# Down projection of a gated feed-forward: three blocks of 128 tokens per group instead of four of 96

## The chip, the cores and the metric

The kernel runs on one core of one Trainium2 chip. The metric is the device time of one execution in microseconds (us), as the median over several runs; lower is better. The core has a matrix engine (TensorE, PE in the profile, its weight loads shown apart as PEld), a vector engine (VectorE, DVE), a scalar engine (ScalarE, ACT), GpSimd (POOL) and a queue engine for transfers (SyncE, SP).

## The reference, cut to what matters

The model has two layers over 32 images of 96 positions (64 image patches and 32 text tokens) with 256 features. The change touches the last piece alone, the gated feed-forward of the second layer, which is added to the residual `h`:

```python
def _L1_ffn_ref(x, w_gate, w_up, w_down):          # x = _layernorm(h): (32, 96, 256)
    SCALE = 1.0 / 127.0                             # w_*: integers, dequantised with SCALE
    gate = jnp.einsum('bsd,hd->bsh', x, wg)         # HIDDEN = 768
    up = jnp.einsum('bsd,hd->bsh', x, wu)
    h = jax.nn.silu(gate) * up
    return jnp.einsum('bsh,dh->bsd', h, wd)         # (32, 96, 256)
...
h = h + _L1_ffn_ref(_layernorm(h, axis=-1), L1_ffn_w_gate, L1_ffn_w_up, L1_ffn_w_down)
return h
```

All values are float32.

## The kernel before, in words

The kernel is one program of several blocks run one after the other (embedding, attention, attention and gating, experts, wave attention, final feed-forward). In each block every engine has its own instruction stream, and semaphores connect them. The 32 images are worked on in G = 8 groups of GB = 4 images, so a group is 384 tokens (GT = 384, T = 96 positions for each image). The residual `h` lies in SBUF with the position on the partition: 96 partitions, and in each the groups, the images and the 256 features.

The last block (lines 2296 to 2396) is the feed-forward. Its weights are already in SBUF, and its input `hnT` too, with the features on the partition. For one group:

- `up(i, s)` on TensorE (lines 2306 to 2315) computes, for each of the KF = 6 chunks of 128 hidden features, a gate bank and an up bank of 128 x 384 in PSUM. Each takes two matmuls (KD = 2) with 384 moving columns. So `up` fills 12 banks a group; they go round the ring `ru` of four banks (banks 0 to 3), and a bank may be refilled only when it has been drained.
- `gates(g)` on ScalarE (line 2349) takes each gate bank through SiLU into `sg`, which has two buffers.
- `mul(i, s)` on VectorE (line 2365) multiplies `sg` with the up bank and writes `hid`, hidden features on the partition, two buffers of six chunks of 384 tokens. It drains the up bank and counts `hid_ready`.
- `down(i, s)` on TensorE (lines 2317 to 2330) waits for all six chunks. For each image it sums six matmuls: the stationary operand is 96 token columns of `hid`, the moving operand is `wd`, 256 columns. Two images share a PSUM bank, so a group fills two banks of the ring `rd` (banks 4 to 7), each with 12 matmuls, and there are 24 matmuls in all.
- `add(i, s)` on VectorE (line 2376) adds a bank of 96 x 512 to the rows of `h`, two instructions for a group, and then counts `rows_ready`. SyncE (line 2395) sends the group's rows to the output.

Nothing plans the order: it is written out. TensorE's is up(0), then up(g+1), down(g) for g = 0 to 5, at the end up(7), down(6), down(7). VectorE's is mul(0), then mul(g+1), add(g), at the end mul(7), add(6), add(7). A float32 matmul appears as two MATMUL and two LDWEIGHTS instructions in the profile, so that the 24 matmuls of a `down` are 48 records.

Of the kernel before, what the change touches and what calls it, by code (L numbers as in the profile page):

```python
# [17 lines left out]
ALU = mybir.AluOpType  # L18
# [3 lines left out]
P = 128  # L22
B = 32
T = 96
IMG = 64
TXT = 32
D = 256
KD = D // P
GB = 4
G = B // GB  # L30
GT = GB * T
# [16 lines left out]
KF = FFN // P  # L48
# [77 lines left out]
def program(nc, a, out):  # L126
    top = ExitStack()
    with top:
# [10 lines left out]
        def ring(first, n, per_group, gap=None, late=2, groups=G):  # L139
            ids = range(first, first + n)  # L140
            r = Ring([banks[i] for i in ids], [filled[i] for i in ids], [drained[i] for i in ids],
                     [count[i] for i in ids], per_group, gap, late, groups)
            for i, c in zip(ids, r.end()):
                count[i] = c
            return r
# [3 lines left out]
        h = big.take([T, G, GB, D])  # L149
# [150 lines left out]
        with block:  # L300
            @block.sync
            def _(sp):
                sp.dma_start(wpT, a["wpT"]).then_inc(wp_loaded, 16)
                sp.dma_start(patches[:, 0], a["patches"][0]).then_inc(x_loaded[0], 16)
                for dst, src in ((posb, "pos2"), (tokb, "tokb"), (ident, "ident"), (gb, "gb")):
                    sp.dma_start(dst, a[src]).then_inc(const_ready, 16)
                sp.dma_start(h[IMG:T].rearrange("p g b d -> p (g b) d"), a["txt"]).then_inc(const_ready, 16)
                sp.dma_start(patches[:, 1], a["patches"][1]).then_inc(x_loaded[1], 16)
                with sp.Fori(1, G // 2) as i:
                    for s in range(2):  # L310

                        sp.wait_ge(filled[1], 2 * i + s - 1)
                        sp.dma_start(patches[:, s], a["patches"][2 * i + s]).then_inc(x_loaded[s], 16)
                for n in w:
                    sp.dma_start(w[n], a[n]).then_inc(w1_loaded, 16)
                sp.wait_ge(w1_loaded, 16 * len(w))
# [1190 lines left out]
        start = route.take([T, E])  # L1507
# [253 lines left out]
        wd = late.take([P, KF, D])  # L1761
# [532 lines left out]


        fin = Space(arena, late.at, ARENA)
        hid = fin.take([P, 2, KF, GT])
        sg = fin.take([P, 2, GT])
        hid_ready, rows_ready = sem("hid_ready"), sem("rows_ready")
        ru = ring(0, 4, 2 * KF)  # L2300
        rd = ring(4, 4, 4, groups=G // 2)
        block = nc.Block()
        with block:
            @block.tensor
            def _(pe):
                def up(i, s):
                    g = 2 * i + s
                    for c in range(KF):
                        for j, w_ in enumerate((wg, wu)):
                            m = 2 * c + j  # L2310
                            ru.wait_free(pe, g, m)
                            for k in range(KD):
                                last = nc.tensor.matmul(ru.bank(m)[:, 0:GT], w_[:, k, c * P:(c + 1) * P], hnT[:, k, g, :],  # L2313
                                                        start=(k == 0), stop=(k == KD - 1))
                            ru.fill(last, m)

                def down(i, s):
                    g = 2 * i + s
                    pe.wait_ge(hid_ready, KF * g + KF)
                    for j in range(2):  # L2320
                        m = 2 * (s % 2) + j
                        gg = i + s // 2
                        rd.wait_free(pe, gg, m)
                        for bb in range(2):
                            b = 2 * j + bb
                            for c in range(KF):
                                last = nc.tensor.matmul(rd.bank(m)[0:T, bb * D:(bb + 1) * D],  # L2327
                                                        hid[:, s % 2, c, b * T:(b + 1) * T], wd[:, c, :],
                                                        start=(c == 0), stop=(c == KF - 1))
                        rd.fill(last, m)  # L2330

                up(0, 0)
                with pe.Fori(0, G // 2 - 1) as i:
                    for s in range(2):
                        up(i, s + 1)
                        down(i, s)
                up(G // 2 - 1, 1)
                down(G // 2 - 1, 0)
                down(G // 2 - 1, 1)

            @block.scalar
            def _(act):
                def gates(g):
                    for c in range(KF):
                        m = 2 * c
                        ru.wait_filled(act, g, m)
                        if not (isinstance(g, int) and g == 0 and c < 2):
                            act.wait_ge(hid_ready, KF * g + c - 1)
                        ru.drain(nc.scalar.activation(sg[:, c % 2, :], ru.bank(m)[:, 0:GT], ACT.Silu), m)

                gates(0)
                with act.Fori(1, G) as g:
                    gates(g)

            @block.vector
            def _(v):
                def mul(i, s):
                    g = 2 * i + s
                    if not (isinstance(i, int) and i == 0 and s < 2):
                        rd.wait_filled(v, i + s // 2 - 1, 2 * (s % 2) + 1)  # L2360
                    for c in range(KF):
                        m = 2 * c + 1
                        v.wait_ge(ru.drained[(m - 1) % 4], ru.before(g, m - 1) + 1)
                        ru.wait_filled(v, g, m)
                        ru.drain(nc.vector.tensor_tensor(hid[:, s % 2, c, :], sg[:, c % 2, :], ru.bank(m)[:, 0:GT],
                                                         ALU.mult), m)
                        v.wait_ge(ru.drained[m % 4], ru.before(g, m) + 1)
                        v.sem_inc(hid_ready, 1)

                def add(i, s):  # L2370
                    g = 2 * i + s
                    for j in range(2):
                        m = 2 * s + j
                        rd.wait_filled(v, i, m)
                        rows = h[:, g, 2 * j:2 * j + 2, :]
                        rd.drain(nc.vector.tensor_tensor(rows, rows, rd.bank(m)[0:T, :].rearrange("p (b d) -> p b d", b=2),  # L2376
                                                         ALU.add), m)
                    for j in range(2):
                        v.wait_ge(rd.drained[2 * s + j], rd.before(i, 2 * s + j) + 1)
                    v.sem_inc(rows_ready, 1)  # L2380

                mul(0, 0)
                with v.Fori(0, G // 2 - 1) as i:
                    for s in range(2):
                        mul(i, s + 1)
                        add(i, s)
                mul(G // 2 - 1, 1)
                add(G // 2 - 1, 0)
                add(G // 2 - 1, 1)

            @block.sync
            def _(sp):
                with sp.Fori(0, G) as g:
                    sp.wait_ge(rows_ready, g + 1)
                    sp.dma_start(out[:, bass.ds(GB * g, GB), :], h[:, g]).then_inc(out_stored, 16)
                sp.wait_ge(out_stored, 16 * G)
# [95 lines left out]
```

## Time and profile before

| what | value |
|---|---|
| median of 3 runs | 1969.21 us (1963.9 to 1969.49) |
| profiled execution, its own time | 1957.91 us |
| span of that execution in the trace | 1956.1 us |
| last block, from its first matmul (1742.88 us) to the end of the span | 213.22 us |
| TensorE busy in the whole span | 1642.8 us (84%) |
| VectorE / ScalarE / GpSimd busy in the whole span | 805.4 / 853.0 / 677.5 us |
| mean granted TensorE clock | 0.898 of full |

The profiled execution is one more execution beside the three of the median. Busy shares are means over blocks with different limits; the change touches only the last block, so the rows below are mostly from it. "Idle before" is the time that an engine sat idle just ahead of a group of instructions, and what follows the arrow is what ended it. MATMUL durations run from entry to result and overlap; the pace of the engine is read from the distance of starts.

### The profile page before, as it was taken

How to read it: one execution, taken by the hardware profiler on the slowest of the kernel's cores; microseconds unless marked ns; L12 is line 12 of the kernel's file. 1: busy time of each engine (PE TensorE's matmuls, PEld its weight loads, DVE VectorE, ACT ScalarE, POOL GpSimd, SP SyncE). 2: the span in 40 equal slices, each digit the busy share in tenths (PEclk: the TensorE clock that was granted, in tenths of full speed). 3: DMA queues.
4: the chain of work that ended last, by engine and by line, in shares of the span. 5: the costliest groups of instructions: out<-in, count | busy, mean ns of one | idle time of the engine just before them, and what ended most of it. 6: DMA issues, size and time to landing. Idle time of an engine off the chain costs nothing. (4 is left out here: it accounts for less than half of the span.)

```text
span 1956.1 us, 37660 instructions
## 1 busy us (share of the span) xinstructions
PE 1642.8 (84%) x11488; PEld 1207.7 (62%) x11489; DVE 805.4 (41%) x2123; ACT 853.0 (44%) x3258; POOL 677.5 (35%) x766
## 2 busy tenths in 40 slices
PE   7479999999968877877329999999936888769999
PEld 6346666666646665656229999999914454446666
DVE  6645666666535555555310000000045666521111
ACT  1147777777737656665014444444332333211110
POOL 3545665666524455555311111111035342300000
PEclk9689999999978888887559999999967898779999
DMA  5322222222100001020334544555381111000000
GB/s 182 137 66 62 57 59 59 58 57 61 45 20 14 26 24 67 27 72 17 111 134 174 186 175 180 186 185 180 101 218 33 34 39 33 8 17 9 16 16 25
DMA packets 79607, 154.96 MB, mean 79 GB/s; under 512 B 27136, under 2 KB 62272, under 8 KB 71056
## 3 DMA queue, kind: packets, MB, share of 16 engines
q1 hardware_dynamic: 69600, 137.38, 22.3%
q0 software_dynamic: 7760, 13.54, 2.2%
q10 hardware_dynamic: 2176, 3.15, 0.4%
q8 instruction: 39, 0.64, 0.2%
q14 instruction: 32, 0.26, 0.1%
HBM read 101.42 MB, written 17.98 MB: 61 GB/s over the span
## 5 line engine op out<-in xcount | busy, mean ns | idle before, releaser
L1621 PE MATMUL bank<-arena 128*128 128x128 f32 x1760 | 206.7, 276 | 0.0
L1621 PEld LDWEIGHTS bank<-arena 128*128 128x128 f32 x1760 | 202.2, 193 | 0.1
L1633 PE MATMUL bank<-arena 128*128 x880 | 198.9, 379 | 0.0
L1407 ACT ACTIVATE arena<-bank,arena 96x96 f32<-96x96 f32 x512 | 164.4, 352 | 61.9 <-DVE arena L1165 49.2
L420 ACT ACTIVATE arena<-bank,arena 96x96 f32<-96x96 f32 x512 | 164.8, 336 | 54.4 <-DVE arena L411 52.9
L766 POOL TENSOR_TENSOR arena<-arena 128x384 f32<-128x384 f32 x128 | 127.2, 999 | 169.0 <-PE bank L544 102.5
L1704 DVE TENSOR_TENSOR arena<-bank,arena 128x256 f32<-128x256 f32 x55 | 23.4, 425 | 392.1 <-PE bank L1633 392.1
L1589 POOL DMA_INDIRECT arena<-norm_rows,arena x55 | 52.4, 953 | 356.5 <-DMA arena<-token_list 354.8
L1633 PEld LDWEIGHTS bank<-arena 128*128 128x128 f32 x880 | 163.1, 190 | 19.9
L1738 ACT ACTIVATE arena<-bank,arena 128x128 f32<-128x128 f32 x440 | 125.7, 368 | 91.3 <-PE bank L1621 91.3
L1345 POOL TENSOR_TENSOR arena<-arena 96x384 f32<-96x384 f32 x128 | 104.7, 827 | 127.8 <-DVE arena L1169 125.9
L673 DVE TENSOR_TENSOR arena<-bank,arena 128x384 f32<-128x384 f32 x256 | 129.4, 547 | 18.4 <-PE bank L516 15.6
L2313 PE MATMUL bank<-arena 128*128 (+1 forms) x384 | 126.9, 492 | 4.0 <-PEq L1991 4.0
L1035 PE MATMUL bank<-arena 96*96 96x96 f32 x512 | 76.0, 278 | 57.8 <-DVE arena L1174 42.9
L1724 ACT ACTIVATE arena<-bank,arena 128x128 f32<-128x128 f32 x110 | 44.5, 455 | 180.5 <-PE bank L1607 180.5
L411 DVE TENSOR_REDUCE arena<-bank 96x4 f32<-96x384 f32 x128 | 65.2, 548 | 126.5 <-PE bank L544 123.0
L516 PE MATMUL bank<-arena 128*128 128x384 f32 x256 | 114.0, 529 | 0.6 <-ACTq L797 0.6
L432 POOL TENSOR_TENSOR arena<-arena 96x384 f32<-96x384 f32 x128 | 105.9, 837 | 23.9 <-DVE arena L427 23.1
L1407 ACT ACTIVATION_READ_ACCUMULATOR arena<-bank,arena 96x1 f32 x512 | 111.6, 218 | 0.0
L1035 PEld LDWEIGHTS bank<-arena 96*96 96x96 f32 x512 | 54.0, 142 | 88.1 <-issue 34.8
L2313 PEld LDWEIGHTS bank<-arena 128*128 128x128 f32 x384 | 73.8, 193 | 54.7 <-issue 6.0
L420 ACT ACTIVATION_READ_ACCUMULATOR arena<-bank,arena 96x1 f32 x512 | 103.6, 202 | 0.0
(227 smaller groups left out, 3060.7 us busy)
## 6 DMA issues: line engine op xcount, KB each, us to landing
arena<-in_W1b SPq DMA_DIRECT2D x55, 1028.0 KB, 4.7
arena<-arena SPq DMA_DIRECT2D x512, 48.0 KB, 2.0
arena<-in_W SPq DMA_DIRECT2D x8, 1024.0 KB, 5.6
expert_rows<-arena SPq DMA_DIRECT2D x55, 128.0 KB, 1.7
arena<-in_patches SPq DMA_DIRECT2D x8, 768.0 KB, 4.3
arena<-arena SPq DMA_DIRECT2D x16, 384.0 KB, 2.9
arena<-arena ACTq DMA_DIRECT2D x8, 384.0 KB, 2.9
norm_rows<-arena SPq DMA_DIRECT2D x8, 384.0 KB
```

The costliest lines, as they stand in the source:

```text
L420: last = nc.scalar.activation(prob[:, s, b, :], rs.bank(n)[0:T, b * T:(b + 1) * T], ACT.Exp, bias=mx[:, s, b:b + 1], accum_out=sm[:, s, b: ...
L432: nc.gpsimd.tensor_tensor(prob[:, s], prob[:, s], inv[:, s, :].unsqueeze(2).broadcast_to([T, GB, T]), ALU.mult).then_inc(att_norm, 1)
L516: r_.fill(nc.tensor.matmul(r_.bank(m)[:, 0:GT], w[("wuq", "wuk")[i]][:, c * P:(c + 1) * P], (cq, ckv)[i][:], start=True, stop=True), m)
L673: ins = nc.vector.tensor_tensor(dst[:, c % 2, i, :].rearrange("p (b t) -> p b t", b=GB), src, w[table][:].unsqueeze(1).broadcast_to([P, GB ...
L766: nc.gpsimd.tensor_tensor(rot[:, c % 2, x, :], prodC[:, c % 2, x, :], swapped[:, c % 2, x, :], ALU.add).then_inc(rotated[x], 1)
L1035: last = nc.tensor.transpose(rt.bank(n)[0:T, b * T:(b + 1) * T], prob2[:, n % RING2, b, :], ident[0:T, 0:T])
L1345: nc.gpsimd.tensor_tensor(prob2[:, s], prob2[:, s], inv2[:, s, :].unsqueeze(2).broadcast_to([T, GB, T]), ALU.mult).then_inc(att_norm, 1)
L1407: last = nc.scalar.activation(prob2[:, s, b, :], rs.bank(n)[0:T, b * T:(b + 1) * T], ACT.Exp, bias=mx2[:, s, b:b + 1], accum_out=sm2[:, s, ...
L1621: last = nc.tensor.matmul(r1.bank(m)[:, j * P:(j + 1) * P], W1s[:, s % AHEAD, at:at + P], xT[:, s % 2, k, :], start=(k == 0), stop=(k == K ...
L1633: last = nc.tensor.matmul(r2.bank(s)[:, 0:D], midT[:, s % 2, k, :], W2[:, bass.ds(e, 1), k, :], start=(k == 0), stop=(k == KH - 1))
L1738: last = nc.scalar.activation(midT[:, s % 2, c, :], r1.bank(m)[:, j * P:(j + 1) * P], ACT.Gelu, bias=W1s[:, s % AHEAD, KD * HID + c:KD * H ...
L2313: last = nc.tensor.matmul(ru.bank(m)[:, 0:GT], w_[:, k, c * P:(c + 1) * P], hnT[:, k, g, :], start=(k == 0), stop=(k == KD - 1))
```

## The change

The down projection takes its tokens in three blocks of 128 instead of four of 96. A block ("third") is 32 consecutive positions of all four images. For that, `hid` is laid out as (third, image, position within the third), and `mul` writes it through a rearranged pattern of 4 x 3 x 32 elements. A block's six matmuls have 128 stationary columns and the same 256 moving ones, and fill 128 partitions of a bank. Blocks 0 and 1 share the first bank of a group, block 2 has the second alone. The output has the images in blocks of 32 partitions, while `h` has the positions on its partitions, so the add is made in pieces of 32 partitions and 256 features: eight from the first bank and four from the second.

```diff
-        hid = fin.take([P, 2, KF, GT])
+        THIRDS = ((0, 1), (2,))
+        TT = T // 3
+        hid = fin.take([P, 2, KF, 3, GB, TT])
...
-                        for bb in range(2):
-                            b = 2 * j + bb
+                        for third in THIRDS[j]:
+                            at = third % 2 * D
                             for c in range(KF):
-                                last = nc.tensor.matmul(rd.bank(m)[0:T, bb * D:(bb + 1) * D],
-                                                        hid[:, s % 2, c, b * T:(b + 1) * T], wd[:, c, :],
-                                                        start=(c == 0), stop=(c == KF - 1))
+                                last = nc.tensor.matmul(rd.bank(m)[:, at:at + D],
+                                                        hid[:, s % 2, c, third].rearrange("p b t -> p (b t)"),
+                                                        wd[:, c, :], start=(c == 0), stop=(c == KF - 1))
...
-                        ru.drain(nc.vector.tensor_tensor(hid[:, s % 2, c, :], sg[:, c % 2, :], ru.bank(m)[:, 0:GT],
-                                                         ALU.mult), m)
+                        ru.drain(nc.vector.tensor_tensor(
+                            hid[:, s % 2, c].rearrange("p j b t -> p b j t"),
+                            sg[:, c % 2, :].rearrange("p (b j t) -> p b j t", b=GB, j=3),
+                            ru.bank(m)[:, 0:GT].rearrange("p (b j t) -> p b j t", b=GB, j=3), ALU.mult), m)
...
-                        rows = h[:, g, 2 * j:2 * j + 2, :]
-                        rd.drain(nc.vector.tensor_tensor(rows, rows, rd.bank(m)[0:T, :].rearrange("p (b d) -> p b d", b=2),
-                                                         ALU.add), m)
+                        for third in THIRDS[j]:
+                            at = third % 2 * D
+                            for b in range(GB):
+                                rows = h[third * TT:(third + 1) * TT, g, b, :]
+                                last = nc.vector.tensor_tensor(rows, rows, rd.bank(m)[b * TT:(b + 1) * TT, at:at + D],
+                                                               ALU.add)
+                        rd.drain(last, m)
```

Two places show what moves in the instruction order. On TensorE, at the end of the last block, the two `down` calls that close the kernel stand as follows before (48 matmuls of 96 x 256, after up(7)):

```order
L2333 REGISTER_ALU
L2333 COMPARE_AND_BRANCH
L2313 MATMUL bank<-arena 128x384 x24
L2327 MATMUL bank<-arena 96x256 x48
L2303 UNCONDITIONAL_BRANCH
```

In the changed kernel, at the same place:

```order
L2335 REGISTER_ALU
L2335 COMPARE_AND_BRANCH
L2315 MATMUL bank<-arena 128x384 x24
L2329 MATMUL bank<-arena 128x256 x36
L2305 UNCONDITIONAL_BRANCH
```

Two `down` calls have 36 matmuls instead of 48, each with an output of 128 partitions; `up` keeps its 24.

On VectorE, in the loop, a group's last mul, its two adds and the next group's first mul stand as follows before:

```order
L2363 REGISTER_ALU
L2365 TENSOR_TENSOR arena<-arena,bank 128x384
L113 REGISTER_ALU
L2376 ISA
L2376 TENSOR_TENSOR arena<-arena,bank 96x512
L113 REGISTER_ALU
L2376 ISA
L2376 TENSOR_TENSOR arena<-arena,bank 96x512
L2363 ISA
L113 REGISTER_ALU
L2365 TENSOR_TENSOR arena<-arena,bank 128x384
```

In the changed kernel, the adds of the group's second bank and the next group's first mul (eight more pairs of the same kind, for the first bank, stand ahead of these rows):

```order
L113 REGISTER_ALU
L2383 ISA
L2383 TENSOR_TENSOR arena<-arena,bank 32x256
L2383 ISA
L2383 TENSOR_TENSOR arena<-arena,bank 32x256
L2383 ISA
L2383 TENSOR_TENSOR arena<-arena,bank 32x256
L2383 ISA
L2383 TENSOR_TENSOR arena<-arena,bank 32x256
L2365 ISA
L113 REGISTER_ALU
L2367 TENSOR_TENSOR arena<-arena,bank 128x4x3x32
```

Two adds have become twelve, each with an address instruction of its own, and they stand between the last mul of one group and the first mul of the group after it.

## Rows read from the trace of the kernel before

**Rows 1.** The chain that ended last: start us, us, what.

```profile
1742.92 33.09 PE bank L2313 x96
1776.01 10.36 PE bank L2327 x48
1786.37 15.48 PE bank L2313 x48
...
1915.57 15.48 PE bank L2313 x48
1931.05 20.73 PE bank L2327 x96
1951.79 0.02 issue
1951.81 0.68 DVE arena L2376
```

**Rows 2.** Busy time by stretch; columns are named in the first line.

```profile
core 0: us, PE busy (x) PEld busy (x) DVE busy (x) ACT busy (x) POOL busy (x), PEclk, DMA share, GB/s
0.00:1742.88 1742.88, 1433.90 (x10720) 1071.30 (x10721) 767.83 (x2059) 828.13 (x3209) 677.50 (x766) 0.89 0.28 87
...
1776.01:1956.10 180.09, 175.76 (x673) 116.99 (x671) 31.44 (x53) 17.69 (x36) 0.00 (x0) 1.00 0.06 18
```

**Rows 3.** Groups by form, 1743 to 1957 us, same columns as in rows 7.

```profile
L2327 PE MATMUL bank<-arena 128*96 128x256 f32 x384 | 84.0, 379 | 0.0
L2313 PEld LDWEIGHTS bank<-arena 128*128 128x128 f32 x384 | 73.8, 193 | 54.7 <-issue 6.0
L2327 PEld LDWEIGHTS bank<-arena 128*96 128x96 f32 x384 | 62.6, 163 | 21.6 <-issue 1.1
...
L2365 DVE TENSOR_TENSOR arena<-arena,bank 128x384 f32<-128x384 f32 x48 | 26.6, 554 | 105.5 <-PE bank L2313 105.5
```

**Rows 4.** Timeline of TensorE, experts block, 1024 to 1042 us: start, us, operation.

```profile
1033.20 3.62 PE L1633 MATMUL bank<-arena 128*128 x16
1036.65 0.38 PE L1607 MATMUL bank<-arena 128*128 128x128 f32 x2
```

**Rows 5.** Timeline of VectorE in the embedding, adds of 64 x 256 out of PSUM.

```profile
26.25 1.74 DVE L352 TENSOR_TENSOR arena<-bank,arena 64x256 f32<-64x256 f32 x4
...
35.14 1.74 DVE L352 TENSOR_TENSOR arena<-bank,arena 64x256 f32 x4
```

**Rows 6.** Timeline of VectorE in the embedding, rows of one form back to back.

```profile
23.58 0.40 DVE L223 TENSOR_SCALAR arena<-arena 96x256 f32<-96x256 f32 x1
23.91 0.40 DVE L226 TENSOR_SCALAR arena<-arena 96x256 f32<-96x256 f32 x1
```

**Rows 7.** Groups by form, 1560 to 1957 us: busy us, mean ns | idle before.

```profile
L1964 DVE TENSOR_SCALAR arena<-arena 96x256 f32<-96x256 f32 x20 | 16.9, 902 | 5.6 <-POOL arena L1957 5.6
L2106 DVE SCALAR_TENSOR_TENSOR arena<-arena 96x256 f32 x17 | 7.1, 475 | 0.3 <-DVE arena L2106 0.3
L2229 ACT ACTIVATE arena<-bank 96x512 f32<-96x512 f32 x10 | 5.9, 593 | 13.9 <-PE bank L2045 13.9
```

**Rows 8.** Timeline, all engines, one change from down to up.

```profile
1853.37 10.52 PE L2327 MATMUL bank<-arena 128*96 128x256 f32 x48
...
1858.86 0.68 DVE L2376 TENSOR_TENSOR arena<-arena,bank 96x512 f32 x1 [4.66 <-PE bank L2327]
...
1863.73 5.65 PE L2313 MATMUL bank<-arena 128*128 x17
1864.04 0.68 DVE L2376 TENSOR_TENSOR arena<-arena,bank 96x512 f32 x1 [4.50 <-PE bank L2327]
...
1866.51 0.56 DVE L2365 TENSOR_TENSOR arena<-arena,bank 128x384 f32<-128x384 f32 x1 [1.79 <-PE bank L2313]
```

**Rows 9.** Timeline, all engines, the end of the kernel.

```profile
1930.89 20.88 PE L2327 MATMUL bank<-arena 128*96 128x256 f32 x96
...
1936.27 0.68 DVE L2376 TENSOR_TENSOR arena<-arena,bank 96x512 f32<-96x512 f32 x1 [4.55 <-PE bank L2327]
...
1951.81 0.68 DVE L2376 TENSOR_TENSOR arena<-arena,bank 96x512 f32<-96x512 f32 x1 [4.50 <-PE bank L2327]
```

## The prediction

> **What bounds the kernel now.** I read the chain that ended last first. Over the whole last block it holds TensorE alone: up(0) and up(1), then a regular change of 10.36 us for a `down` and 15.48 us for an `up`, two `down` calls in one piece at the end (20.73 us), and then a single add of 0.68 us [rows 1]. The reader is to see that no wait stands between the pieces. Next come the busy times by stretch: from 1776.01 us to the end TensorE is busy 175.76 of 180.09 us at a granted clock of 1.00, that is at its 2.4 GHz level, VectorE 31.44 us, ScalarE 17.69 us, and GpSimd has no instruction at all [rows 2]. The groups by form say the same from the other side: the mul of VectorE takes 554 ns and sat idle for 105.5 us over its 48 instances, 2.2 us each, waiting for TensorE [rows 3]. So in this block each matmul taken away is time taken away, as long as VectorE keeps up. The blocks before keep their instructions, and I expect no difference there.
>
> **TensorE's part.** 48 records of `down` take 10.36 us [rows 1], 0.2158 us each from start to start (their 379 ns [rows 3] overlap). Three blocks of six matmuls are 36 records. What has to be known is whether a record with 128 stationary columns runs at the same pace as one with 96. The weight load's own duration is 163 ns with 96 columns and 193 ns with 128 [rows 3], so it grows. But the experts block has the very form wanted, 128 stationary and 256 moving columns: 16 records of L1633 start at 1033.20 us and the next matmul starts at 1036.65 us, 3.45 us for 16, 0.2156 us each [rows 4]. I take 0.2158. A `down` is then 36 x 0.2158 = 7.77 us, 2.59 us less. All eight are on the chain: 8 x 2.59 = 20.7 us. A slower limit for the pace comes from the two loads: if the 30 ns by which the load grows were wholly exposed, a record would take 0.246 us, a `down` 8.85 us, and the eight would give 12.1 us.
>
> **VectorE's mul.** It keeps its 384 elements a partition but writes them as a pattern of 4 x 3 x 32, for which VectorE has no row. ScalarE writes such a rearranged tile out of PSUM in 593 ns for 512 elements (L2229, [rows 7]). As the lower bound I take 0.554 us [rows 3], as the upper one twice that, 1.11 us. I choose 0.554, since ScalarE's row, at 1.16 ns an element, shows no penalty beside 1.44 ns an element for the mul now. It lies in the 2.2 us of idle time per mul and costs nothing by either end.
>
> **VectorE's adds.** Two adds of 0.68 us [rows 8] become twelve of 32 x 256. The nearest rows are the embedding's adds, also float32 of 256 elements out of PSUM, whose source starts at partition 0 and 64 in turn: four take 1.74 us, in straight code as in the loop [rows 5]. With 0.42 us for the last of them, a start comes (1.74 - 0.42) / 3 = 0.44 us after the one before. From below, two operations on the same partitions follow each other in 23.91 - 23.58 = 0.33 us [rows 6]. From above, L1964 takes 0.90 us for 256 elements, though this is a stretch in which GpSimd works beside it [rows 7]. I take 0.44.
>
> The spacing of 0.44 against 0.33 is the place for a rule. The Trainium skill (VectorE: DVE Perf Modes, section on two Vector instructions with no wait between them) says that an instruction is held until all earlier ones have finished when an input or the output starts in another group of 32 partitions than the last one did. In the new add the source moves by 32 partitions each time, so by that rule none of the twelve overlaps its predecessor; the trace agrees, 0.44 against 0.33 us. With 0.44 my sum is the one below; with 0.33 it would be 1.3 us more of gain.
>
> **Is there room for twelve adds?** Take one change from down to up [rows 8], with D the start of `down` (1853.37). The first bank's add starts at D + 5.49. The next `up` starts at D + 10.36 now, at U = D + 7.77 afterwards, so the first add starts at U - 2.28. The second bank is full well before its turn comes (at about U + 0.3). Twelve adds end at U - 2.28 + 12 x 0.44 = U + 3.0. Behind them in VectorE's order stands the first mul of the next group, which starts at U + 2.78 now (1866.51 - 1863.73), and then at about U + 3.05; it ends at U + 3.6. Who waits for it? TensorE needs that bank again as the sixth of the twelve of `up`, each 1.29 us (15.48 / 12): at U + 6.45. ScalarE's third gate waits for the same mul, but gets its own bank full only then. So 2.8 us of cover are left, and the adds cost nothing in six of the eight groups. The cover is gone at (6.45 + 2.28 - 0.6) / 12 = 0.68 us an add, a value between my 0.44 and the upper bound. With a mul of 1.11 us, 2.3 us would still be left.
>
> **The end.** Here the adds are bare. Counting from 1930.89 us, where the last two `down` calls start, the first bank's add starts at 5.38 [rows 9], which is 24 x 0.2158 + 0.20. Now the last add starts at 20.92 and ends at 21.60. Afterwards the last `down` has its first bank full after 60 records and its last one after 72: adds can start at 13.15 and 15.74. The adds of group 6 start at 5.38 and are through at about 10.7. The eight of group 7 run from 13.15 to 16.67, and the last four to 16.67 + 3 x 0.44 + 0.42 = 18.41. So this stretch gains 21.60 - 18.41 = 3.2 us, not the 5.2 us of TensorE: the tail gives back 2.0 us. The output transfer after it is the same as now.
>
> **The sum.** 20.7 - 2.0 = 18.7 us less. Against the profiled execution's own 1957.91 us (span 1956.1 and 1.8 around it) that is 1939.2 us. The median of the runs shown is 11.3 us above that execution; nothing of the change touches what made that difference, so I take 18.7 from the median: 1950.5, which I round to 1950 us.
>
> **Rivals.**
> (a) *The weight load is exposed.* If 128 stationary columns set the pace, each record takes 0.246 us: a gain of 12.1 - 2.0 = 10.1 us, so 1959 us. For it speaks that the load's duration grows from 163 to 193 ns; against it the pace of 0.2156 us with just this form [rows 4]. The Trainium skill (TensorE: Matmul & The Clock Gate, LDWEIGHTS) gives columns / 1.2 ns, so a load that grows by a third; no time of this rival is from it.
> (b) *The adds become the bound* (slower than before). If an add takes 0.90 us like L1964, the twelve end at U + 8.5 and the mul behind them at U + 9.1. TensorE stands from U + 6.45 for 2.65 us in each of six groups, 15.9 us. At the end the adds of group 6 last until 5.38 + 10.8 = 16.2, those of group 7 until 27.0, so the stretch takes 5.4 us more instead of 3.2 less. Sum: 6 x 2.59 = 15.5 gained, 15.9 and 5.4 lost, 5.8 us slower: 1975 us. The point from which it decides is about 0.84 us an add, where twelve adds have eaten all gains. Against it: 256 elements out of PSUM took 0.42 us, and the 0.90 us are from a stretch with GpSimd at work, which has no instruction here [rows 2]. A row for in-place adds on 32 partitions is missing, so it is not zero.
> (c) *The matmuls are fewer but nothing is gained*, within 0.3% of before. That needs an add between 0.76 and 0.84 us, or a granted clock that differs from 0.89 in the earlier blocks [rows 2] by enough to hide 18.7 us. The earlier code is the same, and the executions shown lie within 11.6 us of each other, so a difference can shrink but hardly vanish.
>
> **How the numbers follow.** A difference of 0.3%, 5.9 us, is about what a measurement of this kernel can tell from no change. My forecast 0.88 (of which the overlap of adds is a variant), (a) 0.05, (b) 0.03, (c) 0.04. Faster: 0.93; same: 0.04; slower: 0.03. The range: at the low end the profiled execution's level with the whole gain, 1939, and the 1.3 us of overlapping adds, 1938; at the high end rival (a) at 1959, and (b) left out. So 1938 to 1959.
>
> **What would show it.** Right, step by step: the down matmuls are 288 records instead of 384 with starts 0.216 us apart; the pieces of `down` in the chain are 7.8 us, and those of `up` still 15.48; the 96 adds take about 0.42 us each, 0.44 apart; the last add ends 2.7 us, not 0.7, behind the last matmul. The span from 1742.88 us to the end shrinks from 213.2 to about 194.5 us. Wrong, if an idle time of TensorE appears in an `up` ahead of its sixth bank (the adds are late), if the down pieces are over 8 us (weight load), or if the time before 1742.88 us has moved by more than a few us.

## The result, and the profile after

The changed kernel takes 1943.01 us (median of 5 runs, 1942.65 to 1948.11). The kernel before took 1963.90 us (median of 5 runs, 1960.11 to 1969.49). The ratio is 0.9897 with a 95% interval of 0.9877 to 0.9916, so the change makes the kernel about 1% (20 us, between 16 and 24) faster.

The end-to-end time is not the sharpest instrument here. The last block is: its length, from its first matmul to the end of the span, was 213.18 us before (1742.92 to 1956.1), and is 194.35 us after (1746.85 to 1941.2), 18.83 us less. A second profile of the changed kernel gave 194.37 us (1751.83 to 1946.2). In the same two profiles the blocks before it, whose code is untouched, took 1746.85 and 1751.83 us. All further profiles in which these blocks are unchanged scatter as widely there, from 1736.7 to 1751.8 us. The last block of the changed kernel repeats far better: it was measured a third time, in the profile of e7 below, with 194.38 us. The experiments are therefore judged by the last block. (The table of the kernel before counts this block from 1742.88 us; its first matmul starts at 1742.92 us [rows 1], hence 213.18 and not 213.22 us.)

The page of the changed kernel, its first lines (busy us, share of the span, instructions): 96 fewer matmul records and 80 more vector instructions.

```profile
span 1941.2 us, 37608 instructions
## 1 busy us (share of the span) xinstructions
PE 1617.5 (83%) x11392; PEld 1199.6 (62%) x11393; DVE 837.4 (43%) x2203; ACT 851.3 (44%) x3258; POOL 677.9 (35%) x766
```

The groups by form of the last block, beside [rows 3] (busy us, mean ns | idle before):

```profile
L2329 PE MATMUL bank<-arena 128*128 128x256 f32 x288 | 63.3, 379 | 0.0
L2329 PEld LDWEIGHTS bank<-arena 128*128 128x128 f32 x288 | 54.8, 190 | 8.8
L2383 DVE TENSOR_TENSOR arena<-arena,bank 32x256 f32 x72 | 30.0, 416 | 28.9 <-PE bank L2329 27.9
L2367 DVE TENSOR_TENSOR arena<-arena,bank 128x384 f32<-128x384 f32 x48 | 26.6, 554 | 94.2 <-PE bank L2315 91.1 <-issue 3.1
```

The down matmuls are 288 instead of 384 with the same 379 ns each; their weight loads have grown to 190 ns and still lie beside them. The mul with its rearranged output takes 554 ns as before. New is "issue 3.1": VectorE stood 3.1 us, in six places, with nothing to wait for that the profile shows.

The timeline of one change from down to up, beside [rows 8]:

```profile
1849.52 7.93 PE L2329 MATMUL bank<-arena 128*128 128x256 f32 x36
...
1855.01 5.16 DVE L2383 TENSOR_TENSOR arena<-arena,bank 32x256 f32 x12 [4.66 <-PE bank L2329]
...
1857.30 13.06 PE L2315 MATMUL bank<-arena 128*128 x40
...
1860.99 0.56 DVE L2367 TENSOR_TENSOR arena<-arena,bank 128x384 f32<-128x384 f32 x1 [0.81 <-issue]
```

The `down` now lasts 1857.30 - 1849.52 = 7.78 us instead of 10.36. The twelve adds take 5.16 us, (5.16 - 0.416) / 11 = 0.431 us apart. The next mul follows them 0.81 us later.

And the end of the kernel, beside [rows 9]:

```profile
1919.27 15.70 PE L2329 MATMUL bank<-arena 128*128 128x256 f32 x72
1924.65 5.16 DVE L2383 TENSOR_TENSOR arena<-arena,bank 32x256 f32<-32x256 f32 x12 [4.55 <-PE bank L2329]
...
1932.43 5.16 DVE L2383 TENSOR_TENSOR arena<-arena,bank 32x256 f32<-32x256 f32 x12 [2.61 <-PE bank L2329]
```

The last group's twelve adds start 13.16 us after the last two `down` calls do, and end at 18.32. Before, the last add ended at 21.60.

The list of waits of TensorE in the last block has one entry, the one at its start, which was there before: no `up` waits for VectorE.

```profile
PE bank L2315 <- PEq L1991: 3.9, 1, 3.9
```

A warning on one view: the chain that ended last, which had named the bound so well before [rows 1], now holds almost nothing. It is followed back through the last two adds and stops there.

```profile
by line: DVE arena L2383 0.0%; issue 0.0%
4 pieces in order of time: start us, us, what
1936.72 0.01 issue
1936.73 0.42 DVE arena L2383
1937.15 0.01 issue
1937.16 0.43 DVE arena L2383
```

### The profile page after: what moved, and what is told of

The parts are those of the page before. It is cut to its first block and busy times, and to the rows that moved or that the text cites. A ratio compares the mean times of both kernels' runs of the same rounds, so it can differ in the third digit from the quotient of the medians.

```text
span 1941.2 us, 37608 instructions
## 1 busy us (share of the span) xinstructions
PE 1617.5 (83%) x11392; PEld 1199.6 (62%) x11393; DVE 837.4 (43%) x2203; ACT 851.3 (44%) x3258; POOL 677.9 (35%) x766
```

## The experiments

The theory: TensorE sets the pace of the whole last block, so each record that goes away is 0.216 us gained; VectorE's adds are covered in the loop (done while TensorE works on) and bare behind the last matmul. The rivals: the small adds cost something in the loop as well, or the gain is not the matmuls'.

| kernel | last block, us | against |
|---|---|---|
| before | 213.18 | |
| changed | 194.35, again 194.37 | -18.8 against before |
| e1, before with small adds | 214.44 | +1.3 against before |
| e2, changed with large adds | 192.23 | -2.1 against changed |
| e3, adds that read one block of 32 partitions | 193.39 | -1.0 |
| e6, no wait for own adds | 194.22 | -0.1 |
| e4, four more adds a group | 196.04 | +1.7 |
| e5, eight more adds a group | 205.28 | +10.9 |
| e8, last group by thirds | 192.31 | -2.0 |

e3, e4, e5 and e6 were executed once each (1944.56, 1934.52, 1957.07 and 1947.10 us), and by the scatter of the earlier blocks these times tell nothing: e4, with more work, has the shortest. Only their last blocks are compared.

### e1: the kernel before with the adds cut up

```diff
-                        rows = h[:, g, 2 * j:2 * j + 2, :]
-                        rd.drain(nc.vector.tensor_tensor(rows, rows, rd.bank(m)[0:T, :].rearrange("p (b d) -> p b d", b=2),
-                                                         ALU.add), m)
+                        for third in range(3):
+                            part = slice(third * T // 3, (third + 1) * T // 3)
+                            for bb in range(2):
+                                rows = h[part, g, 2 * j + bb, :]
+                                last = nc.vector.tensor_tensor(rows, rows, rd.bank(m)[part, bb * D:(bb + 1) * D],
+                                                               ALU.add)
+                        rd.drain(last, m)
```

> The kernel before with the adds alone cut up: the down projection keeps its four blocks of 96 tokens, but each bank is added in six pieces of 32 partitions x 256 features, twelve adds of a group instead of two. My theory (TensorE sets the pace, VectorE's adds are covered but for those behind the last matmul): TensorE's pieces stay 10.36 and 15.48 us with no wait in an up, and only the six adds behind the last matmul show, 5 x 0.43 + 0.42 = 2.6 us for 0.68, so the last block takes 213.2 + 1.9 = 215.1 us and the time is 0.1% over before. Rival (small adds are not covered, in whole or in part): TensorE waits in an up ahead of its sixth bank in six groups, and the block is longer by six times that wait as well, 218 us or more.

Measured: last block 214.44 us. TensorE's pieces are 10.36 and 15.48 us, unchanged, with no wait in an up. The end of its timeline:

```profile
1937.09 20.88 PE L2327 MATMUL bank<-arena 128*96 128x256 f32 x96
...
1958.01 2.27 DVE L2379 TENSOR_TENSOR arena<-arena,bank 32x256 f32<-32x256 f32 x6 [2.91 <-PE bank L2327]
```

The six adds behind the last matmul take 2.27 us instead of 0.68, 1.6 us more. Expected were 2.6 us and 1.9 us more; e3 shows why they are shorter (three of their five steps stay on the same partitions). The block grew by 1.3 us and not by 1.6, since its first two `up` took 0.34 us less in this execution (32.75 us for 96 records instead of 33.09): the granted clock of their first 9 us was 0.83, and 0.79 in the kernel before. So small adds alone cost their tail and nothing in the loop. In the times this kernel came out at a ratio of 0.9975 (0.9951 to 0.9999) to before, which a last block that is 1.3 us longer cannot have brought. The code of the blocks before it is the same, and their length varies by 15 us between the profiles; I take the ratio for such a difference, which no run here proves.

### e2: the changed kernel with large adds

The sums land on rows that they don't belong to, and the last 32 partitions of each bank are left out.

```diff
-                        for third in THIRDS[j]:
-                            at = third % 2 * D
-                            for b in range(GB):
-                                rows = h[third * TT:(third + 1) * TT, g, b, :]
-                                last = nc.vector.tensor_tensor(rows, rows, rd.bank(m)[b * TT:(b + 1) * TT, at:at + D],
-                                                               ALU.add)
-                        rd.drain(last, m)
+                        n = len(THIRDS[j])
+                        rows = h[:, g, 2 * j:2 * j + n, :]
+                        rd.drain(nc.vector.tensor_tensor(
+                            rows, rows, rd.bank(m)[0:T, 0:n * D].rearrange("p (b d) -> p b d", b=n), ALU.add), m)
```

> The changed kernel with its matmuls (three blocks of 128) and its rearranged mul, but with one add of 96 partitions for each bank, 96 x 512 and 96 x 256, so the rows are not added where they belong (the fourth 32 partitions are left out). My theory: the whole of TensorE's 20.7 us is gained, and the tail is one add of 0.42 us: the last block takes 213.2 - 20.7 - 0.3 = 192.2 us, 2.2 us less than the 194.4 of the changed kernel. Rival (the small adds also cost time in the loop, somewhere not seen): it is more than 3 us below the changed kernel. Rival (the small adds cost nothing): 194.4 us.

Measured: last block 192.23 us (192.2 expected); time 1938.14 us, ratio to before 0.9856 (0.9828 to 0.9884). The end of its timeline:

```profile
1913.29 15.70 PE L2329 MATMUL bank<-arena 128*128 128x256 f32 x72
...
1929.03 0.42 DVE L2381 TENSOR_TENSOR arena<-arena,bank 96x256 f32<-96x256 f32 x1 [1.91 <-PE bank L2329]
```

The last add ends 16.16 us after the start of the last two `down` calls; in the changed kernel it is 18.32. That is 2.16 us, and the two blocks differ by 2.12 us. Against the kernel before, e2 gains 20.95 us, of which 0.26 us is its shorter last add (0.42 instead of 0.68). So the matmuls bring 20.7 us, the small adds take 1.9 us of it back (2.12 - 0.26), all of it at the end, and nothing is left over.

### e3: do the adds hold each other?

```diff
-    rd.bank(m)[b * TT:(b + 1) * TT, at:at + D]
+    rd.bank(m)[0:TT, at:at + D]
```

> The changed kernel, but every add reads partitions 0 to 31 of its bank, so that three of the four images get the first image's rows. Within one block of positions the source and the target now stay on the same 32 partitions. Theory A (an add is held until the one before has finished when its source or target moves to other partitions): the spacing falls from 0.43 us to about 0.33 us within a block, twelve adds take about 4.3 us instead of 5.16, and the last block is about 0.8 us shorter (eight and four adds in the tail, less what waits for TensorE). Theory B (0.43 us is what an add out of PSUM of 256 elements takes with its address instruction, wherever it lies): twelve adds still take 5.16 us.

Measured: twelve adds take 4.25 us (4.3 expected), the last block 193.39 us, 0.96 us less (0.8 expected).

```profile
1903.97 4.25 DVE L2383 TENSOR_TENSOR arena<-arena,bank 32x256 f32 x12 [4.66 <-PE bank L2329]
...
1934.88 4.25 DVE L2383 TENSOR_TENSOR arena<-arena,bank 32x256 f32<-32x256 f32 x12 [3.52 <-PE bank L2329]
```

Theory A holds. Here the target's partitions change twice in the eleven steps. With 0.431 us for those two and 0.404 us for the last add itself (the mean of this run), the other nine are (4.25 - 0.404 - 0.862) / 9 = 0.332 us apart. e1 checks the pair of numbers: its six adds change partitions in two of five steps and last 0.409 us each, which gives 2 x 0.431 + 3 x 0.332 + 0.409 = 2.27 us, as measured. So it is the move to other partitions that costs 0.10 us a step, with the same sizes, sources and address instructions. The Trainium skill states the rule (VectorE: DVE Perf Modes, section on two Vector instructions with no wait between them): a Vector instruction is held until the earlier ones have finished when its input or output starts in another group of 32 partitions. These runs agree with it (0.431 us with a move, 0.332 without) and add the price.

### e6: what VectorE does for 0.8 us behind its adds

VectorE no longer waits for its own adds; SyncE waits for the two banks' signals itself.

```diff
-                    for j in range(2):
-                        v.wait_ge(rd.drained[2 * s + j], rd.before(i, 2 * s + j) + 1)
-                    v.sem_inc(rows_ready, 1)
...
-                with sp.Fori(0, G) as g:
-                    sp.wait_ge(rows_ready, g + 1)
-                    sp.dma_start(out[:, bass.ds(GB * g, GB), :], h[:, g]).then_inc(out_stored, 16)
+                for i in range(G // 2):
+                    for s in range(2):
+                        g = 2 * i + s
+                        for j in range(2):
+                            sp.wait_ge(rd.drained[2 * s + j], rd.before(i, 2 * s + j) + 1)
+                        sp.dma_start(out[:, bass.ds(GB * g, GB), :], h[:, g]).then_inc(out_stored, 16)
```

> The changed kernel without VectorE's wait for its own adds and its signal to SyncE; SyncE waits for the two banks' own signals instead. In the changed kernel VectorE stands 0.81 us between the last add and the next mul, with no engine to wait for. Theory A (it is the wait for its own adds and the semaphore instructions behind it): the gap falls to 0.3 us or less. Theory B (it is the address and wait instructions of the mul itself): the gap stays at 0.6 to 0.8 us. In both cases the last block stays at 194.4 us within 0.3 us, since TensorE does not wait for that mul.

Measured: the mul starts 0.03 us behind the last add.

```profile
1905.76 5.16 DVE L2383 TENSOR_TENSOR arena<-arena,bank 32x256 f32 x12 [4.66 <-PE bank L2329]
1910.95 0.55 DVE L2367 TENSOR_TENSOR arena<-arena,bank 128x384 f32<-128x384 f32 x1
```

Theory A holds: the gap is the wait for its own adds with the semaphore and address instructions that have to follow it; the wait and the signal were taken out together, so their shares are not known. In the changed kernel the gap is 0.34, 0.85, 0.34, 0.81, 0.34 and 0.41 us. The two long ones are where VectorE goes back to the start of its loop, the 0.41 is where it leaves it, and the three of 0.34 are inside the loop's body. In e6 it is 0.03 us at all six places, so going back costs nothing visible without the wait. The last block stays at 194.22 us, 0.13 us less, as TensorE does not wait for that mul. The 0.13 us is at the end: from the last add to the end of the span it is 3.46 us instead of 3.61. The kernel before has the same wait. There it was hidden, since the mul was late anyway, waiting for TensorE until 1866.51 [rows 8]. The same is seen in e3: with adds that are 0.9 us shorter, the mul after them again waits for TensorE in all six places.

### e4 and e5: how large is the cover?

n = 4 in e4 and 8 in e5. The extra adds write a tile that nobody reads.

```diff
+        spare = fin.take([TT, 12, D])
...
+                        for x in range(n if j == 0 else 0):
+                            last = nc.vector.tensor_tensor(spare[:, x, :], wd[0:TT, 0, :],
+                                                           rd.bank(m)[x % 4 * TT:(x % 4 + 1) * TT, 0:D], ALU.add)
                         rd.drain(last, m)
```

> The changed kernel with four more adds of 32 x 256 per group on VectorE, written to a spare tile that nobody reads: sixteen instead of twelve. Counted from the start U of the next up: sixteen adds end at U + 4.6, the mul behind them, after the 0.81 us gap that the trace of the changed kernel shows, ends at U + 6.0, and TensorE needs its bank at U + 6.45. My theory (a cover of 2.2 us): no wait of TensorE in any up, only the tail is longer, by 4 x 0.43 = 1.7 us, so the last block takes 194.35 + 1.7 = 196.1 us. Rival (VectorE's work is paid for as such, covered or not): eight times 1.7, 208 us.

> The same with eight more adds, twenty for a group. They end at U + 6.3; with the gap of 0.81 us the mul ends at U + 7.7, 1.2 us after TensorE needs the bank. My theory with the gap counted (cover 2.2 us): TensorE waits about 1.3 us in each of six groups ahead of the sixth bank of an up, 7.9 us in all, and the tail is 4.5 us longer: last block 206.8 us. The prediction's own count, without the gap (cover 2.8 us): a wait of 0.6 us in six groups, 202.5 us. Rival (there is another cover and TensorE never waits): 198.8 us.

Measured with four more: last block 1932.7 - 1736.66 = 196.04 us (196.1 expected). TensorE has no wait but the one at the block's start. Of the 32 more adds, 28 cost nothing: 1.69 us is what four cost in the tail (4 x 0.43). The mul behind a long gap ends at U + 5.96, 0.5 us before TensorE needs its bank.

Measured with eight more: last block 1955.3 - 1750.02 = 205.28 us, between the two counts (206.8 with the gap, 202.5 without) and nearer to the first. TensorE and VectorE at one of the six places:

```profile
1814.88 6.61 PE L2316 MATMUL bank<-arena 128*128 x20
...
1822.04 0.55 DVE L2368 TENSOR_TENSOR arena<-arena,bank 128x384 f32<-128x384 f32 x1 [0.86 <-issue]
...
1822.65 1.56 PE L2316 MATMUL bank<-arena 128*128 x4 [1.16 <-DVE arena L2368]
```

TensorE stops after 20 records, the fifth bank, and goes on when the mul has ended: the sixth bank is where the cover runs out, as the prediction had it. The list of waits of TensorE shows

```profile
PE bank L2316 <- DVE arena L2368: 4.9, 6, 1.2
```

and from the starts of the pieces the six `up` are longer by 0.91, 1.42, 0.91, 1.39, 0.90 and 0.98 us, 6.5 in all. (The list has 4.9 because it counts idle time alone. The idle time begins when the record before has ended, 0.16 us after the next one would have started, and the 28 records behind it take 0.11 us more than at full pace.) The last add ends at 1949.94 + 1.71 = 1951.65 us, 22.69 us after the start of the last two `down` calls (1928.96) instead of 18.32, a tail that is 4.4 us longer. Together that makes the 10.9 us. I had counted the gap as 0.81 us in each group. In e5 it is 0.34, 0.86, 0.34, 0.82, 0.34 and 0.41 us, as in the changed kernel (e6), which explains why four of the six places came out shorter. With these gaps the count gives 0.75, 1.27 and 0.82 us where 0.91, 1.42 and 0.98 were measured, 0.15 us too little at each place.

### e8: a shorter tail

The last group's blocks lie in three banks (two of the down ring, one of the up ring that is free by then), each with a signal, four adds and a transfer of 32 partitions of its own.

```diff
+                for third in range(3):
...
+                    for c in range(KF):
+                        last = nc.tensor.matmul(tail_banks[third][:, 0:D],
+                                                hid[:, 1, c, third].rearrange("p b t -> p (b t)"),
+                                                wd[:, c, :], start=(c == 0), stop=(c == KF - 1))
+                    last.then_inc(tail_filled, 1)
...
+                for third in range(3):
+                    v.wait_ge(tail_filled, third + 1)
+                    for b in range(GB):
+                        rows = h[third * TT:(third + 1) * TT, G - 1, b, :]
+                        last = nc.vector.tensor_tensor(rows, rows, tail_banks[third][b * TT:(b + 1) * TT, 0:D],
+                                                       ALU.add)
+                    last.then_inc(tail_added, 1)
...
+                for third in range(3):
+                    part = slice(third * TT, (third + 1) * TT)
+                    sp.wait_ge(tail_added, third + 1)
+                    sp.dma_start(out[part, GB * (G - 1):GB * G, :], h[part, G - 1]).then_inc(out_stored, 16)
```

> The changed kernel with another end: the last group's three blocks of positions lie in three banks and are signalled, added and sent to the output one by one. My theory (the tail of the changed kernel is eight adds that can start only when two blocks are done, plus four): the adds of the last group end 17.45 us after the start of the last two down calls instead of 18.3, and the last transfer is a third of the size. The last block takes 0.9 to 1.5 us less than 194.35, about 193.1 us; in the median time this is 0.05% and not to be told apart. Rival (the transfer of 32 partitions is as long as that of 96, and issuing three costs more): 193.5 us or nothing gained.

> The changed kernel once more, on the same chip as the runs beside it, to compare e8 with, and to see how much its last block and the blocks before it vary between executions. The last block: 194.35 us within 0.2. The blocks before it: anywhere in a span of 10 us, as in the traces so far (first matmul of the last block between 1740.9 and 1751.1 us).

Measured: last block 192.31 us against 194.37, 2.06 us less, more than the 0.9 to 1.5 expected. The rival (three transfers cost as much or more) falls.

```profile
1928.47 1.71 DVE L2413 TENSOR_TENSOR arena<-arena,bank 32x256 f32<-32x256 f32 x4 [0.77 <-PE bank L2350]
1931.06 1.72 DVE L2413 TENSOR_TENSOR arena<-arena,bank 32x256 f32<-32x256 f32 x4 [0.89 <-PE bank L2350]
```

With the last two `down` calls starting at 1915.32 us, the last add ends at 17.46 (17.45 expected): 0.86 us of the gain. The rest, 1.2 us, lies behind the last add, and there the expectation was too small: from the last add to the end of the span it is 1935.2 - 1932.78 = 2.4 us with 128 KB, and was 1941.2 - 1937.59 = 3.6 us with 384 KB. In the times the two can't be told apart, as expected: 1945.77 us (8 runs, 1937.0 to 1948.81, ratio to before 0.9916, 0.9893 to 0.9939) beside 1942.98 us (4 runs, 1933.61 to 1954.05, 0.9898, 0.9833 to 0.9963) for the changed kernel. The shorter tail shows only in the trace.

### e7: the same rewrite where TensorE waits

It is made on top of the changed kernel, in the wave attention's output projection; the tile `f` is written through the same rearranged pattern as `hid`.

```diff
-                                last = nc.tensor.matmul(rc.bank(6 + j)[0:T, bb * D:(bb + 1) * D],
-                                                        f[:, k, b * T:(b + 1) * T], wout[:, k, :],
+                                last = nc.tensor.matmul(rc.bank(6 + j)[:, at:at + D],
+                                                        f[:, k, third * P:(third + 1) * P], wout[:, k, :],
                                                         start=(k == 0), stop=(k == KD - 1))
...
+                            for b in range(GB):
+                                rows = h[part, g, b, :]
+                                last = vec.tensor_tensor(rows, rows,
+                                                         rc.bank(6 + j)[b * T // 3:(b + 1) * T // 3, at:at + D], ALU.add)
```

> The changed kernel with the same rewrite in the block before, the output projection of the wave attention: three blocks of 128 tokens instead of four of 96, twelve adds of 32 x 256 instead of two of 96 x 512. TensorE saves 4 records of 0.216 us a group, 0.86 us, but in the trace it then stands waiting for VectorE and ScalarE, and VectorE gets 5.16 us of adds for 1.27, on the way to the next normalisation. My theory (a rewrite of this kind pays only where TensorE is the chain): slower than the changed kernel, by up to 3.9 us a group, that is by 10 to 31 us, likeliest 20. Rival (VectorE has idle time enough here too): no change within 3 us. Rival (TensorE's busy time counts wherever it falls): 6.9 us faster.

Measured: 1969.46 us (10 runs, 1967.34 to 1975.12), a ratio of 1.0046 (1.0025 to 1.0067) to before, where the changed kernel has 0.9897: the whole gain is gone and more, 26 to 29 us. The last block begins at 1778.92 us, after 1736.7 to 1751.8 in all other profiles, and is the same in length (1973.3 - 1778.92 = 194.4). The changed kernel's timeline of VectorE in the wave block:

```profile
1610.23 1.27 DVE L2160 TENSOR_TENSOR arena<-arena,bank 96x512 f32 x2
1611.63 1.40 DVE L1940 BATCH_NORM_STATS2 arena<-arena 96x6 f32 x4
```

and e7's, at the same place of another group:

```profile
1621.39 5.15 DVE L2167 TENSOR_TENSOR arena<-arena,bank 32x256 f32 x12
1626.67 1.40 DVE L1940 BATCH_NORM_STATS2 arena<-arena 96x6 f32 x4
```

The statistics of the next normalisation stand right behind the adds and start 3.9 us later. TensorE pays for it: ahead of the last normalisation's transposes it waited 5.66 us for VectorE in the changed kernel, and 9.34 us here.

```profile
1740.43 0.91 PE L1973 MATMUL bank<-arena 96*128 96x96 f32 x4 [5.66 <-DVE arena L1964]
```

```profile
1760.32 2.83 PE L2077 MATMUL bank<-arena 128*128 128x256 f32 x12 [0.76 <-issue]
1772.48 0.90 PE L1973 MATMUL bank<-arena 96*128 96x96 f32 x4 [9.34 <-DVE arena L1964]
```

The theory's sign holds, the number is at the upper end of what was expected, and both rivals fall. But the theory has only a part of the mechanism. From the first matmul of the output projection to the start of the last block, the changed kernel, its second profile and e7 have (columns as in [rows 2]: the length, then the busy times, TensorE's first):

```profile
1502.88:1746.85 243.97, 182.92 (x770) 114.23 (x768) 141.63 (x289) 74.66 (x119) 82.28 (x75) 0.84 0.09 29
```

```profile
1499.83:1751.83 252.00, 190.91 (x770) 117.98 (x768) 142.18 (x289) 74.74 (x119) 82.31 (x75) 0.82 0.09 28
```

```profile
1500.60:1778.92 278.32, 198.78 (x738) 126.73 (x736) 171.53 (x369) 74.84 (x119) 81.59 (x75) 0.76 0.08 25
```

TensorE's idle time, the first number less the second, is 61.1 us in both profiles of the changed kernel and 79.5 us in e7. These 18.5 us are almost wholly waits for VectorE: 7.4 us more ahead of the transposes, and 11.0 us directly for the adds, where it was 0.2 us.

```profile
PE bank L1973 <- DVE arena L1964: 26.8, 8, 8.8
PE bank L2045 <- DVE arena L2160: 0.2, 1, 0.2
```

```profile
PE bank L1973 <- DVE arena L1964: 34.2, 8, 9.4
PE bank L2045 <- DVE arena L2167: 11.0, 7, 3.8
```

The rest of the 26 to 34 us is that TensorE was busy for 8 to 16 us longer with 32 records fewer, at a granted clock of 0.76 instead of 0.84 or 0.82. One group shows it, the second line being e7's, just behind the wait for the adds:

```profile
1611.96 2.86 PE L2045 MATMUL bank<-arena 96*96 96x64 f32 x32
```

```profile
1624.85 5.38 PE L2045 MATMUL bank<-arena 96*96 96x64 f32 x32 [1.21 <-DVE arena L2167]
```

The granted clock of these two pieces is 1.00 and 0.50, that is the 2.4 and the 1.2 GHz level. So the same work took 2.5 us longer here, more than the wait ahead of it. Whether the longer waits brought the lower clock is not shown; no run here separates the two.

## Why the prediction was right, point by point

- *TensorE sets the pace of the last block.* Right: the large term, 2.59 us for each of eight `down` calls, came as forecast (7.77 us, measured 7.78 and 7.77), and e2, which has them without the small adds, shows them undiluted: 213.18 - 192.23 = 20.95 us, of which 0.26 are its shorter last add.
- *128 stationary columns run at the pace of 96.* Right, from a row of another block with the same form. The weight load grew from 163 to 190 ns and stayed hidden; rival (a) would have left the pieces at 8.85 us.
- *The rearranged mul costs nothing.* Right, 554 ns both times. The trace had no row for it; the room of 2 us was not needed.
- *An add every 0.44 us.* Measured 0.431; the choice between 0.33 and 0.90 fell on the right row. e3 shows why: the sources move to other partitions at each step.
- *The cover.* Right that it holds, and right on the bank where it ends (e5), but mis-sized. The step "the first mul then starts at U + 3.05" left out the wait for VectorE's own adds. It started at U + 3.69 and ended at U + 4.25, so 2.2 us of cover were left where I had 2.8. That is so at the two places where VectorE goes back to the start of its loop; at the other four the mul ends at U + 3.8, with 2.6 to 2.7 us left. Nothing of before shows this gap, since it lay in a time in which VectorE was idle anyway. The bound on an add's cost would have been nearer to 0.61 us than to 0.68; with the measured 0.43 it did not matter.
- *The tail gives back 2.0 us.* Right: the last add ends 3.28 us earlier instead of the 5.18 us that TensorE gained, 1.9 us given back.
- *Sum and level.* Forecast 18.7 us, measured 18.83 in the last block; in the times 20.2 us by the ratio, with 16.5 to 24.2 as its interval at 1963.9 us. The time, 1943.0 us, lies 7 us under my 1950, 5.3 us of it because the level I started from (1969.21, three runs) fell to 1963.90 with two more runs. The other 2.2 us (20.9 between the medians, 18.7 forecast) are for the most part scatter of the blocks before, since the last block gave only 18.83. What I called "the blocks before keep their instructions, and I expect no difference there" is true only on average: they vary by 15 us between executions (1736.7 to 1751.8), and my last test of the prediction ("if the time before 1742.88 us has moved by more than a few us") would have been a bad one, since they do so with any of these kernels. The profiles show where a good half of that arises: between the first matmul of the wave attention's output projection and the last block. This stretch took 243.8 to 244.0 us in four profiles (before, changed, e2, e4), all at a granted clock of 0.84, 248.7 to 248.8 in three (e5, e6, e8) at 0.83, and 251.4 to 252.4 in three (the second of the changed kernel, e1, e3) at 0.82. TensorE's idle time in it is 61.1 to 61.8 us in all ten, and its busy time for the same work 182.8, 187.6 and 190 to 191 us, so the difference is TensorE at its lower clock level for longer. The two profiles that give the 18.83 us have the same clock there. Why the clock falls out differently, and what moves the other 10 us before that stretch, stays open.

## What to carry to other kernels

Where one engine is the unbroken chain of a stage, count its instructions times their spacing, and pay for the saving with the idle time of another engine; a row of the same form in any other block gives the spacing. Then work out two places by hand: the point in the loop where the covering engine's next result is due (here the sixth bank), and the tail, where nothing covers anything. The same rewrite in a stage where TensorE itself waits for VectorE turned 1% of gain into 0.5% of loss (e7), so the question is not how many matmuls go away but who waits for whom there. In such a stage look at the granted clock as well: of what e7 lost, only 18.5 us were waits.

## What the runs showed of the hardware that I had not expected

- Behind its adds VectorE needed 0.34 to 0.85 us to wait for their completion, signal it and go on; without that wait the next operation started 0.03 us behind the last add (e6). The long ones are where it goes back to the start of its loop. Such a cost is invisible as long as the engine has something else to wait for.
- The move to other partitions is worth 0.10 us an instruction for float32 adds of 256 elements out of PSUM: 0.431 us apart with it, 0.332 without (e3, and e1 as a check).
- The end of the kernel from the last add on was 3.6 us with a last transfer of 384 KB and 2.4 us with 128 KB (e8).
- In the wave attention block the same instructions, with the same 61 us of TensorE idle, took 244 us in some executions and 252 in others, at a mean granted clock of 0.84 and 0.82.
